# Attention layer, its lead: a second buffer for the turned tiles, and the next pair's tiles turned between V's two fills

## What was changed

There are now two buffers for the turned tiles in the lead: `hT_s` for even pairs and `oT_s`, which the attention part uses only later, for odd ones. TensorE turns the two tiles of the next pair between the two fills of V, where it turned them after both. ScalarE and VectorE follow that order, the counts of `tile_mm` and `tile_ev` are renumbered by `lead_done`, the store of V's second half waits for the new count, and the loops over the first four pairs are unrolled in Python on TensorE, ScalarE and VectorE.

```diff
+        turned = [hT_s[:], oT_s[:].rearrange("p a e c n -> p (a e c n)").rearrange("p (e c n) -> p e c n", e=2, c=DC)]
+
+        def turned_of(pair, lead):
+            return turned[pair % 2] if lead else turned[0]
+
+        def lead_done(pair, fill):
+            if fill < 2:
+                return 8 * pair + fill if pair else fill + 1
+            return 8 * pair + fill + 1 + (2 if fill == 7 and pair < LEAD - 1 else 0)
...
-            def store_v(pair, a):
-                sp.wait_ge(tile_ev, 8 * pair + 7 + a + PAIR_BEFORE)
+            def store_v(pair, a, late=0):
+                sp.wait_ge(tile_ev, 8 * pair + 7 + a + late * a + PAIR_BEFORE)
...
-            with pe.Fori(0, LEAD - 1) as p:
-                for fill in range(2, 8):
+            for p in range(LEAD - 1):
+                for fill in range(2, 7):
                     for part in range(2):
                         stage(p, fill, part, lead=True)
                 for a in range(2):
                     stage(p + 1, a, 0, lead=True)
+                for part in range(2):
+                    stage(p, 7, part, lead=True)
...
-            with act.Fori(0, LEAD - 1) as p:
+            for p in range(LEAD - 1):
                 for fill in range(2, 6):
                     tile_high(p, fill, lead=True)
                 for a in range(2):
...
-            with dve.Fori(0, LEAD - 1) as p:
+            for p in range(LEAD - 1):
                 for a in range(2):
                     tile_stats(p + 1, a)
-                for fill in range(2, 8):
+                for fill in range(2, 7):
                     take(p, fill, lead=True)
                 for a in range(2):
                     take(p + 1, a, lead=True)
+                take(p, 7, lead=True)
```

More of the change, by code:

```diff
@@ L555, in _ @@
                 for a in range(2):
-                    store_v(p, a)
+                    store_v(p, a, late=2)
             for fill in range(2, 6):
@@ L568, in _ @@
             for a in range(2):
-                store_v(LEAD - 2, a)
+                store_v(LEAD - 2, a, late=2)
             load_stacks(2, 2)
@@ L713, in stage @@
                 if part == 0 and lo == 0:
-                    before = LEAD_BEFORE[fill] if lead else fill - 1
-                    pe.wait_ge(tile_ev, 8 * pair + before + 1 + PAIR_BEFORE)
+                    if lead:
+                        before = LEAD_BEFORE[fill]
+                        if before >= 0 or pair > 0:
+                            pe.wait_ge(tile_ev, lead_done(pair + before // 8, before % 8) + PAIR_BEFORE)
+                    else:
+                        pe.wait_ge(tile_ev, 8 * pair + fill + PAIR_BEFORE)
                 if fill < 2:
@@ L724, in stage @@
                 if fill == 2 and part == 0 and lo == 0:
-                    pe.wait_ge(tile_ev, 8 * pair + 2 + PAIR_BEFORE)
+                    pe.wait_ge(tile_ev, (lead_done(pair, 1) if lead else 8 * pair + 2) + PAIR_BEFORE)
+                hT = turned_of(pair, lead)
                 if fill < 6:
@@ L732, in stage @@
                         mm = pe.matmul(bank[:, part * 256:(part + 1) * 256],
-                                       wqkv_s[:, lp, w, d, chunk * 128:(chunk + 1) * 128], hT_s[:, rp, d, :],
+                                       wqkv_s[:, lp, w, d, chunk * 128:(chunk + 1) * 128], hT[:, rp, d, :],
                                        start=(n == 0), stop=(n == 11))
@@ L736, in stage @@
                     tokens = slice((fill - 6) * 128, (fill - 5) * 128)
-                    mm = split_product(bank, hT_s[:, :, :, tokens], wqkv_s[:, :, 2], range(6 * part + lo, 6 * part + hi))
+                    mm = split_product(bank, hT[:, :, :, tokens], wqkv_s[:, :, 2], range(6 * part + lo, 6 * part + hi))
                 if part == 1 and hi == 6:
@@ L994, in tile_high @@
                 bank = bank_of(fill, lead)
-                act.wait_ge(tile_mm, 8 * pair + fill + 1)
+                act.wait_ge(tile_mm, lead_done(pair, fill) if lead else 8 * pair + fill + 1)
                 if fill < 2:
-                    nc.scalar.activation(hT_s[:, 0, :, fill * 128:(fill + 1) * 128],
+                    nc.scalar.activation(turned_of(pair, lead)[:, 0, :, fill * 128:(fill + 1) * 128],
                                          bank.rearrange("p (c n) -> p c n", c=DC), ACT.Copy).then_inc(tile_hi, 1)
@@ L1170, in take @@
                     dve.wait_ge(tile_hi, 6 * pair + fill + 1)
-                    high, low = (hT_s[:, e, :, fill * 128:(fill + 1) * 128] for e in range(2))
+                    high, low = (turned_of(pair, lead)[:, e, :, fill * 128:(fill + 1) * 128] for e in range(2))
                     V.tensor_tensor(low, bank.rearrange("p (c n) -> p c n", c=DC), high.bitcast(F32), ALU.subtract
@@ L1187, in take @@
                     a = fill - 6
-                    dve.wait_ge(tile_mm, 8 * pair + fill + 1)
+                    dve.wait_ge(tile_mm, lead_done(pair, fill) if lead else 8 * pair + fill + 1)
                     dve.wait_ge(v_out[a], 16 * pair + ONE)
```

## What the kernel has to compute

```python
def _sln(h, w, ...):             # layer norm, scaled and shifted by the condition
    ln = (h - mu) / sqrt(var + EPS) * ln_g + ln_b
    return (w @ Wg.T + bg)[:, None, :] * ln + (w @ Wb.T + bb)[:, None, :]

h = _sln(hidden, w, ...)                                  # hidden: (4, 1024, 512)
qkv = (h @ Wqkv.T + bqkv).reshape(B, N, 16, 32, 3)
q, k, v = (moveaxis(qkv[..., j], 2, 1) for j in range(3))
att = softmax(einsum('bhqd,bhkd->bhqk', q, k)) / sqrt(D)
out = moveaxis(einsum('bhqk,bhkd->bhqd', att, v), 1, 2).reshape(B, N, D)
h1 = out @ Wp.T + bp + hidden
return _sln(h1, w, ...) + h1
```

## The kernel as it stood

| | |
|---|---|
| median time | 1467.14 us |
| profiled execution | 1469.71 us, span 1468.0 us |
| mean granted TensorE clock | 0.982 |
| TensorE busy | 1379.9 us (94%) |
| VectorE busy | 923.3 us (63%) |
| GpSimd busy | 835.6 us (57%) |
| ScalarE busy | 709.1 us (48%) |

### Profiler output for the unedited kernel

How to read it: one execution, slowest core, us unless ns; L and a number is a source line. 1 busy time by engine, 2 the same in 40 slices (tenths; PEclk the granted TensorE clock), 3 DMA queues, 4 the chain that set the end, 5 groups by cost and what they waited for, 6 DMA issues and landing times.

```text
span 1468.0 us, 35895 instructions
## 1 busy us (share of the span) xinstructions
PE 1379.9 (94%) x11460; PEld 937.7 (64%) x11460; DVE 923.3 (63%) x1634; ACT 709.1 (48%) x1374; POOL 835.6 (57%) x691
## 2 busy tenths in 40 slices
PE   6898999999999999999999999999899999999994
PEld 4887766767675767667676767676455554545562
DVE  5345766676666767666666667666556666666635
ACT  4221455555555545455454555555454545454441
POOL 2443265656565778878687888876724141313635
PEclk9999899999999999999999999999899999999997
DMA  6567534333334544445454544435342423233221
GB/s 232 158 186 219 124 99 116 96 101 94 108 106 111 155 114 132 98 138 143 129 145 108 151 109 135 108 114 127 109 131 81 110 66 103 84 101 108 70 66 61
DMA packets 216705, 174.13 MB, mean 119 GB/s; under 512 B 105492, under 2 KB 186516, under 8 KB 216632
## 3 DMA queue, kind: packets, MB, share of 16 engines
q1 hardware_dynamic: 214456, 166.83, 42.2%
q0 software_dynamic: 1984, 6.29, 1.1%
q10 hardware_dynamic: 192, 0.07, 0.0%
HBM read 113.29 MB, written 58.51 MB: 117 GB/s over the span
## 4 chain that ended last, share of the span: by engine, by line
PE 75%; DVE 8%; issue 8%; POOL 4%; DMA 2%; SPq 1%; ACT 1%; POOLq 1%; DVEq 0%; ACTq 0%
PE ps_a L767 15%; PE ps_o L798 14%; PE ps_st L781 11%; PE ps_w L732 9%; PE ps_w L679 8%; PE ps_s L811 6%; DVE half_max L1273 5%; PE ps_s L823 3%; PE ps_st L732 3%; PE ps_w L845 1%; PE ps_w L721 1%; PE ps_a L761 1%; PE ps_s L732 1%; PE ps_o L679 1%; ACT p L1047 1%
## 5 line engine op out<-in xcount | busy, mean ns | idle before, releaser
L1273 DVE TENSOR_REDUCE half_max<-ps_a 128x1 f32<-128x512 f32 x1024 | 676.0, 688 | 407.4 <-PE ps_a L767 404.9
L1047 ACT ACTIVATE p<-ps_st 128x512 f32<-128x512 f32 x1024 | 575.9, 599 | 517.5 <-PE ps_st L781 505.2
L1544 POOL TENSOR_TENSOR p<-p 128x1024 f32<-128x1024 f32 x176 | 417.6, 2392 | 243.1 <-PE ps_o L798 242.9
L767 PE MATMUL ps_a<-k_stack,q_stack 96*128 96x512 f32 x1024 | 442.3, 433 | 14.4 <-DVE half_max L1273 9.6
L781 PE MATMUL ps_st<-q_stack,k_stack 98*128 98x512 f32 x1024 | 409.5, 402 | 9.7 <-ACT p L1047 9.7
L767 PEld LDWEIGHTS ps_a<-k_stack,q_stack 96*128 96x128 f32 x1024 | 193.5, 189 | 153.5 <-DVE half_max L1273 66.9
L798 PE MATMUL ps_o<-p,v_head 128*32 128x256 f32 x4096 | 255.4, 383 | 0.0
L781 PEld LDWEIGHTS ps_st<-q_stack,k_stack 98*128 98x128 f32 x1024 | 195.7, 192 | 43.8 <-ACT p L1047 21.5
L798 PEld LDWEIGHTS ps_o<-p,v_head 128*32 128x32 f32 x4096 | 125.3, 110 | 104.3 <-issue 30.3
L732 PEld LDWEIGHTS ps_w<-hT_s,wqkv_s 128*128 128x128 f32 x1056 | 155.0, 191 | 17.2
L732 PE MATMUL ps_w<-hT_s,wqkv_s 128*128 128x256 f32 x1056 | 159.1, 283 | 0.0
(11 more groups left out here) (167 smaller groups left out, 1034.5 us busy)
## 6 DMA issues: line engine op xcount, KB each, us to landing
qk_scratch<-qkT_s SPq DMA_DIRECT2D x108, 256.0 KB, 2.4
q_stack<-qk_scratch SPq DMA_DIRECT2D x192, 128.0 KB, 2.6
k_stack<-qk_scratch SPq DMA_DIRECT2D x192, 128.0 KB, 2.8
x_tile<-in_x SPq DMA_DIRECT2D x34, 256.0 KB, 5.0
gq_s<-gain_bias_scratch SPq DMA_DIRECT2D x16, 512.0 KB, 4.4
v_scratch<-v_parts SPq DMA_DIRECT2D x32, 256.0 KB, 3.3
v_head<-v_scratch SPq DMA_DIRECT2D x64, 128.0 KB, 2.1
att_scratch<-o_stage SPq DMA_DIRECT2D x240, 32.0 KB, 1.5
```

Of the source, the lines that this page charges most:

```text
L767: pe.matmul(ps_a[:, parity, :], q_stack[0:96, s, t * 128:(t + 1) * 128], k_stack[0:96, s, half * 512:(half + 1) * 512], start=True, stop=T ...
L1047: nc.scalar.activation(p32[:, k, e * 512:(e + 1) * 512], ps_st[:, ST_BANK[2 * k + e], :], ACT.Exp).then_inc(exp_done, 1)
L1273: V.tensor_reduce(half_max[:, s % 2, item:item + 1], ps_a[:, parity, :], AX.X, ALU.max).then_inc(a_used, 1)
L1544: G.tensor_tensor(p32[:, slot, :], p32[:, slot - 2, :], p32[:, slot, :], ALU.add).then_inc(pair_added, 1)
```

## Timing with the edit

New time over old: 0.9959, so close to no change.

The changed kernel takes 1462.56 us (median of 7 runs, 1461.39 to 1464.53), the one before 1467.49 us in the same runs: ratio 0.9959, 95% interval 0.9946 to 0.9971, or 4.9 us faster. A second measurement gave 0.9970 (0.9958 to 0.9983). The profiled execution took 1462.56 us, its span is 1460.8 us, its mean granted clock 0.981.

A forecast was written before the change was run, and what follows sets the result against it. TensorE was taken to bound the lead, standing still only at the boundaries. Three boundaries of 1.57 us sum to 4.7 us, 1467.14 - 4.7 = 1462.4 us; the prediction was 1462.5 us, range 1460.0 to 1465.3 us.

The forecast's parts named there:

- the splits fit under V's second fill: Lead boundaries: transposes to end of both splits, 2.55 us, fit under V's second fill of 2.97 us, so the wait goes.
- The price of one boundary, 1.57 us: Lead: TensorE's wait after the transposes for ScalarE and VectorE to split the turned tiles, 1.57 us saved at each of three.
- the fourth boundary gives nothing: Fourth to fifth pair: its 1.57 us only lengthen a later wait, 3.15 us for VectorE, so 4.7 us in all, not 6.3.
- the unrolled loops cost nothing: Loops of the lead: unrolling them should cost nothing.
- the normalised tiles are still in time, by half a microsecond: Lead: tiles asked for about 3 us earlier; GpSimd ends them at 74.48, moved transposes begin at 74.9 at the earliest.
- the rival of the prediction, 1469 us: Lead: tiles or x late, longer last-pair wait lengthens lower clock, 1469 us; no own chance, slower by over 0.2% had 0.04.
- everything behind the lead is shifted as a whole: Behind the lead: nothing takes the 4.7 us back, so the whole saving reaches the kernel's time.

## Looking back

### Why the prediction held, and which term was mis-sized

The main cause of the measured outcome: at three boundaries of the lead TensorE no longer waits for ScalarE and VectorE to split the turned tiles, since they do it under V's second fill. From the first product of V in the first pair to that in the fourth passed 59.51 us before and 53.96 us with the change, 5.55 us less. The kernel became 4.9 us faster (ratio 0.9959, interval 0.9946 to 0.9971; 0.9970 in a second measurement). The forecast was 1462.5 us, the median 1462.56 us. That closeness is partly luck, as one term was too small and the interval of the ratio is 3.7 us wide.

**The forecast that the splits fit under V's second fill.** It held: in the trace of the changed kernel VectorE ended them at 78.26 us, and TensorE wanted them at 79.38. Both halves of the change are needed. With the new order but one buffer, ScalarE could begin only after the fill, a pair took 20.40 us where it took 19.84 before and 17.98 with the change, and the kernel was slower than before (ratio 1.0017, interval 1.0006 to 1.0028).

**The price of one boundary, 1.57 us.** This is the step that missed, by size: a boundary gave back 5.55 / 3 = 1.85 us. The 1.57 us were read from the idle column, which counts from the modelled end of the last transpose. That record overlaps the one behind it by 0.25 us when TensorE doesn't wait (75.70 + 1.04 against 76.49), and this overlap is lost in a wait too. From start to start the transposes cost 2.61 us before and 0.79 us after, a difference of 1.82 us. The trace before had a hint of it: the record of V's second fill has 2.97 us, but the transposes behind it start 2.81 us after it. With 1.85 us the sum would have been 5.55 us, which is the gain of the lead, while the medians moved by 4.9 and 3.9 us. The Trainium skill says in "Perfetto Trace Analysis", section "Summary: the profiler window per engine type", that the end of a TensorE record is an estimate; the trace agrees, with the overlap of 0.25 us.

**The forecast that the fourth boundary gives nothing.** It held. With the first three boundaries changed and the fourth as before, the ratio was 0.9968, between the two of the full change; with the fourth alone it was 1.0002 (0.9989 to 1.0014). The reason is that the fifth pair goes on only when x of the sixth pair has come, because VectorE takes its statistics ahead of the row maxima that TensorE waits for. The issue of that load hangs on a chain that starts from the last of the four Q and K fills of the fourth pair: the store of its rows (2.49 us to land), twelve loads of the stacks and one of gains issued by SyncE (6.0 us), then the load of x itself (4.95 us). No step of it goes through V or the transposes. TensorE's restart behind that wait came 17.50 us after the fourth pair's first product of V with the new fourth boundary and 17.61 us with the old one. In seven traces, of old and new order, this distance was the time of the load of x (4.89 to 6.01 us) and 12.53 to 12.55 us. With x issued ahead of the stacks the restart came after 14.54 us, and the wait was gone: that shows that the load of x was what hid the boundary. What the boundary saves goes into two waits rather than the one forecast: 0.82 us for the k stack and 3.09 us for the maxima, where boundary and maxima took 1.67 and 3.15 us before; the two sums differ by 0.91 us because the load of x took 4.95 us instead of 5.84. No run has x early together with the old fourth boundary, so what that boundary would pay there is open. The Trainium skill says in "Perfetto Trace Analysis", section "Summary: the profiler window per engine type", that the record of a DMA issued by SyncE leaves out the movement of the data; the trace agrees, with 0.91 us for the two issues of x and 4.95 us from the first one to the data that the statistics wait for.

**The forecast that the unrolled loops cost nothing.** It held: with the loops unrolled alone the ratio was 0.9999 (0.9989 to 1.0009), and a pair took 19.90 us where it took 19.84.

**The forecast that the normalised tiles are still in time, by half a microsecond.** It held, with 0.9 us to spare at the tightest boundary, the second (74.78 to 75.70 us). So the rival of the prediction, 1469 us because these tiles or x come late, did not come true. Part of the margin is luck. The load of x for this pair took 4.88 us in the trace of the changed kernel and 5.62 us in the one before; with 5.62 us some 0.2 us would have been left, an estimate from these two times. At the third and fourth boundary the margin was 1.05 and 1.18 us.

**The forecast that everything behind the lead is shifted as a whole.** It can't be confirmed to the microsecond. The three boundaries gave 5.55 us and the two medians 4.9 and 3.9 us. The time from the first product with v_head to the end of the span bears it out, with 1301.2 us before and 1300.9 and 1301.0 us in two traces of the changed kernel. But in the five traces of other kernels it was 1298.7 to 1303.3 us, and ahead of that single executions of the same program differ by more than the microsecond in question: the load of x took 4.95 us in one trace of the changed kernel and 6.01 us in another, and the stretch from the restart to the first product with v_head 33.55 and 35.06 us.

### What to carry to other kernels

Price a wait of TensorE from start to start of its neighbours, with and without the wait if both are in the trace, not from the idle column; here that is 1.82 us against 1.57. Before counting a wait once for each repetition, follow what the piece behind the last repetition waits for: three of four boundaries paid 1.85 us each and the fourth nothing, because a load of x issued behind thirteen other loads came later anyway. To turn tiles ahead of the work that still reads the old ones needs a second buffer; with the order alone the kernel was 0.17% slower than before.

### What the runs showed that was not expected

With the load of x of the sixth pair issued ahead of the loads of the stacks, the fifth pair's wait of 3.09 us was gone, and the gain was larger than that wait. The ratio was 0.9921 (0.9901 to 0.9940) against 0.9959 and 0.9970 of the changed kernel, or 5.6 to 7.2 us. In that trace the granted clock was 1.00 from 120 to 160 us, 2.4 GHz throughout. In the seven other traces, all with a wait of 2.2 to 3.9 us for the maxima, at least one of the two stretches of 20 us was below 1.00 (0.74 to 0.91), with products at 1.2 GHz among them.

The slow products lie in two places, and only one of them is right behind that wait. From the restart behind the long wait to the end of a later, short wait for the maxima passed 18.0 us where the products ran at full clock and 19.4 to 19.5 us where a part of them did not. That part was slow in five of the seven traces with the long wait, and at full clock in the other two. The second place begins behind two short waits of 0.5 and 0.95 us. The changed kernel first, then the one with x early:

```profile
142.90 0.49 PE L783 MATMUL ps_a<-k_stack,q_stack 96*128 96x512 f32 x1 [0.51 <-DVEq L1303]
144.35 1.09 PE L783 MATMUL ps_a<-k_stack,q_stack 96*128 96x512 f32 x2 [0.95 <-DVE half_max L1291]
...
153.85 2.47 PE L748 MATMUL ps_w<-hT_s,wqkv_s 128*128 128x256 f32 x12
```

```profile
139.20 0.50 PE L783 MATMUL ps_a<-k_stack,q_stack 96*128 96x512 f32 x1 [0.50 <-DVEq L1303]
140.64 1.10 PE L783 MATMUL ps_a<-k_stack,q_stack 96*128 96x512 f32 x2 [0.94 <-DVE half_max L1291]
...
147.99 1.61 PE L748 MATMUL ps_w<-hT_s,wqkv_s 128*128 128x256 f32 x12
```

Both kernels have these waits, but the twelve products took 2.47 us in one and 1.61 us in the other. From the second short wait to the first product with v_head passed 15.57 us (144.35 to 159.92) and 12.56 us (140.64 to 153.20), which is the whole difference of these two traces behind the restart. The kernel with nothing but its loops unrolled, which has the long wait, took 12.53 us there too. So the long wait costs its own length, 3.0 to 4.0 us from V to the restart, and in some executions 1.5 us of slow clock right behind it. Whether it also brings on the slow stretch in the second place, worth up to 3.0 us, is not shown by the one trace without it.

Which stretch is slow isn't fixed by the program. The two traces of the changed kernel show 1.00 and 0.91 in 120 to 140 us, and the kernel with nothing but its loops unrolled 1.00 in 140 to 160 us where the kernel before has 0.84. The Trainium skill says in "TensorE: Matmul & The Clock Gate", section "Part 1: The HAM clock gate (the "warmup" mystery)", that the same kernel can show different numbers of slow matmuls from run to run; the two traces of one program agree. What decides it here stays open.
